# A scan and expert layer on one core: TensorE transposes of the identity, whose results nobody reads, at seven places

### Which function is being tuned?

```python
def layer(x, ...):                                    # x: (1, 2048, 128) float32
    x = x + attn(layernorm(x), ...)
    return x + ffn(layernorm(x), ...)

def attn(x, W_in, dw_weight, dw_bias, W_out, skip, dt_bias, theta_raw, k_raw):
    z, xc, dt_raw, bc = split(x @ W_in.T, [256, 512, 516])
    u = silu(causal_conv4(xc, dw_weight) + dw_bias)   # 4 heads of 64
    dt = clip(softplus(dt_raw + dt_bias), 1e-4, 0.1)
    By, Bv = split(l2norm(bc[..., 0, :]))             # 128 states each
    Cy, Cv = split(l2norm(bc[..., 1, :]))
    A, kdamp = (pi * sigmoid(theta_raw)) ** 2, 0.5 * sigmoid(k_raw)
    def step(y, v):                                   # along the 2048 tokens
        denom = 1 + dt * kdamp + dt ** 2 * A
        v = (v - dt * A * y + dt * u * Bv) / denom
        y = y + dt * v + dt * u * By
        return y, v, sum(y * Cy) + sum(v * Cv)
    o = scan(step)
    return ((o + skip * u) * silu(z)) @ W_out.T

def ffn(h, ...):                                      # 8 routed experts, 1 shared
    p = softmax(h @ router_w + router_b)
    weights = p where p is among the two largest, else 0
    shared = gelu(h @ sw1 + sb1) @ sw2 + sb2
    return shared + sum_e weights[e] * (gelu(h @ rw1[e] + rb1[e]) @ rw2[e] + rb2[e])
```

### What was edited?

`keep_busy` issues n transposes of the identity. They went into a corner of GV, and now go into the HB bank whose use comes next, behind the wait that this use has anyway. There are more of them in the first stage (22, 3 and 15 where there were 10, 1 and 7). New are: five behind each of VectorE's steps 14 to 31 of the first group, and only then the group's first two projections, which were issued ahead; three behind each of a group's first seven fills; four behind its first pair; and in the last tile of the first three groups five inside `tail`, between its first matmuls and its output, seven ahead of `op`, and five ahead of the second norm's transposes.

```diff
@@ -88,7 +88,9 @@
 (F_STATS, F_XN, F_XNT, F_LOGITS, F_EXP, F_LOG1P, F_ROWS, F_BCAST, F_LOG, F_SCAN, F_CENTRE) = (
     0, 2, 3, 5, 6, 7, 8, 9, 13, 15, 17)
 F_LOG_HEADS = F_BCAST + 1
-WARM = (10, 1, 7)
+WARM = (22, 3, 15)
+IDLE_STEP, PER_STEP, PER_FILL, AT_FIRST_PAIR = 14, 5, 3, 4
+AT_TAIL, AT_OUT, AT_NORM = 5, 7, 5
 
 
 def due(g, k, lag):
@@ -447,6 +449,8 @@
                 return HB[n % 2]
 
             def norm_T(kind, g):
+                if kind == LN2 and whole(g):
+                    keep_busy(AT_NORM)
                 pe.wait_ge(ln_xn, ln_index(kind, g) + 1)
                 hb = h_bank("xnT" if kind == LN1 else "xnT2", g)
                 for c in range(*(UNITS[g][1:] if kind == LN2 else (0, GT))):
@@ -483,8 +487,25 @@
 
             def keep_busy(n):
 
+                free = uses[0]
+                if free >= 2:
+                    pe.wait_ge(h_free, free - 1)
                 for _ in range(n):
-                    pe.transpose(GV[1][:, G_COLS], ident[:], ident[:])
+                    pe.transpose(HB[free % 2][:, 0:TS], ident[:], ident[:])
+
+            def first_pairs(g):
+
+                if g == 0:
+                    for i in range(IDLE_STEP, DS):
+                        pe.wait_ge(step, 3 * (i + 1))
+                        keep_busy(PER_STEP)
+                for q in range(2):
+                    proj(KP * g + q)
+                for n in range(1, FILL_OPS):
+                    pe.wait_ge(fill, FILL_OPS * g + n)
+                    keep_busy(PER_FILL)
+                pe.wait_ge(vc_done, KP * g + 1)
+                keep_busy(AT_FIRST_PAIR)
 
             def u_part(g, i, j, hb):
 
@@ -648,6 +669,8 @@
                         last = pe.matmul(RR[rows(h), (h // 2) * 2 * NS:(h // 2 + 1) * 2 * NS], u[:, head(h)],
                                          vts[(NH * tile + h) % 8], start=True, stop=True)
                     last.then_inc(r_done, 1)
+                if tile % GT == GT - 1 and tile < END:
+                    keep_busy(AT_TAIL)
                 pe.wait_ge(gm_done, NH * (tile + 1))
                 pe.wait_ge(xi_done, tile + 1)
 
@@ -677,6 +700,8 @@
             def op(tile):
 
                 g, c = divmod(tile, GT)
+                if c == GT - 1 and tile < END:
+                    keep_busy(AT_OUT)
                 pe.wait_ge(skip_done, g + 1)
                 pe.wait_ge(y1_done, tile + 1)
                 for i in range(2):
@@ -704,8 +729,7 @@
 
             pe.wait_ge(ld_f, LD_F)
             pe.wait_ge(ab_done, 1)
-            for q in range(2):
-                proj(q)
+            first_pairs(0)
             for g in range(NG):
                 for k in range(STEPS_OF[g]):
                     for tile in due(g, k, OUT):
@@ -750,8 +774,7 @@
                         if e:
                             expert_out(g, e - 1)
                     expert_out(g, NE)
-                    for q in range(2):
-                        proj(KP * (g + 1) + q)
+                    first_pairs(g + 1)
             norms_back(END)
             tail_T(END - 1)
             router(EARLY)
```

### What did one profiled run look like?

One profiled execution on the slowest core, in us unless ns is written; L12 is line 12 of the kernel. 1 busy time (PEld: TensorE's weight loads), 2 busy tenths in 40 slices (PEclk: granted clock), 3 DMA queues, 4 the chain that ended last, 5 costly groups with the idle time before them and its releaser, 6 DMA issues.

```text
span 543.7 us, 9589 instructions
## 1 busy us (share of the span) xinstructions
PE 438.9 (81%) x3238; PEld 353.5 (65%) x3238; DVE 460.0 (85%) x1275; ACT 256.2 (47%) x501; POOL 289.1 (53%) x367
## 2 busy tenths in 40 slices
PE   5850158996989968897799958898799977998997
PEld 4740147885757657685666757687575756786986
DVE  5699986989999997989999996998999997789542
ACT  1551226563475526453555624445547533434463
POOL 2017867768208757668406656675603766678100
PEclk9995559998999979999989998999999998999999
DMA  7500000000000010000000000000000000000000
GB/s 215 164 0 0 1 1 2 1 2 1 0 1 1 1 40 0 2 1 2 1 0 2 0 21 1 2 1 3 0 1 1 2 0 21 1 2 1 2 11 10
DMA packets 8434, 7.06 MB, mean 13 GB/s; under 512 B 1593, under 2 KB 7618, under 8 KB 8258
## 3 DMA queue, kind: packets, MB, share of 16 engines
q1 hardware_dynamic: 8386, 6.46, 4.0%
HBM read 5.41 MB, written 1.05 MB: 12 GB/s over the span
## 4 chain that ended last, share of the span: by engine, by line
DVE 40%; PE 31%; POOL 15%; issue 9%; ACT 3%; DMA 0%; SPq 0%; DVEq 0%; POOLq 0%; ACTq 0%
DVE tpA L1272 5%; DVE GV L1272 5%; DVE xr L1420 5%; PE HB L493 4%; POOL vt L1602 4%; PE BC L590 4%; DVE BC L1283 4%; POOL rinv L1637 3%; POOL big L1599 3%; PE HB L550 3%; PE GV L612 2%; DVE mm L1320 2%; DVE GV L1283 2%; PE HB L480 2%; PE RR L648 2%
## 5 line engine op out<-in xcount | busy, mean ns | idle before, releaser
L590 PE MATMUL BC<-xnT,winT 128*128 128x128 f32 x512 | 78.7, 303 | 52.6 <-ACT pr L901 29.7
L590 PEld LDWEIGHTS BC<-xnT,winT 128*128 128x128 f32 x512 | 69.3, 211 | 59.8 <-issue 30.7
L1599 POOL TENSOR_TENSOR big<-mm 128x256 f32<-128x256 f32 x64 | 50.1, 783 | 74.8 <-DVE mm L1320 74.7
L1622 POOL TENSOR_SCALAR uT<-uT,skipT 128x512 f32<-128x512 f32 x8 | 17.0, 2138 | 85.2 <-DVE w L1405 53.4
L1602 POOL TENSOR_TENSOR vt<-mm 128x256 f32<-128x256 f32 x64 | 58.0, 906 | 0.0
L542 PE MATMUL HB<-xnT,w 128*128 128x512 f32 x108 | 53.4, 619 | 3.1 <-ACT gtm L986 2.4
L923 ACT ACTIVATE big<-GV 128x256 f32<-128x256 f32 x60 | 23.1, 384 | 64.8 <-PE GV L615 63.6
L612 PE MATMUL GV<-big,vt 128*128 128x128 f32 x256 | 44.4, 299 | 10.5 <-POOL vt L1602 10.4
L1318 DVE TENSOR_TENSOR mm<-BC,pr 128x512 f32<-128x512 f32 x64 | 44.2, 690 | 8.1 <-POOL vt L1602 2.9
L1611 POOL TENSOR_TENSOR mm<-ab,pr 128x256 f32<-128x256 f32 x48 | 41.3, 881 | 17.8 <-ACT pr L901 17.8
L612 PEld LDWEIGHTS GV<-big,vt 128*128 128x128 f32 x256 | 36.4, 205 | 16.6 <-POOL vt L1602 14.2
(11 more groups left out here) (215 smaller groups left out, 1160.4 us busy)
## 6 DMA issues: line engine op xcount, KB each, us to landing
xr<-in_x SPq DMA_DIRECT2D x4, 256.0 KB, 4.8
winT<-in_w_inT SPq DMA_DIRECT2D x1, 1024.0 KB, 6.4
w<-in_rw SPq DMA_DIRECT2D x1, 1024.0 KB
out<-xr SPq DMA_DIRECT2D x3, 256.0 KB, 2.3
taps<-in_dw_wT SPq DMA_DIRECT2D x1, 512.0 KB, 3.7
w<-in_sw SPq DMA_DIRECT2D x2, 128.0 KB
out<-xr SPq DMA_DIRECT2D x2, 128.0 KB, 1.8
winT<-in_w_inT SPq DMA_DIRECT2D x1, 130.0 KB, 2.7
```

The lines of the kernel that those rows point to most:

```text
L590: last = pe.matmul(b[:, j * TS:(j + 1) * TS], winT[:, col:col + NS], xt, start=True, stop=True)
L1599: pool.tensor_tensor(wt[q % 8][:], m[:, 0], m[:, 3], ALU.add)
```

### How fast was the old version?

| what | value |
|---|---|
| median of 2 runs | 548.53 us |
| profiled execution | 545.48 us, span 543.7 us |
| mean granted TensorE clock | 0.936 |
| PE busy | 438.9 us (81%) |
| PE weight loads busy | 353.5 us (65%) |
| VectorE busy | 460.0 us (85%) |
| GpSimd busy | 289.1 us (53%) |
| ScalarE busy | 256.2 us (47%) |
| chain that ended last | VectorE 40%, PE 31%, GpSimd 15%, issue 9%, ScalarE 3% |

### What happened to the run time?

The kernel now needs 0.98% more time.

The changed kernel takes 554.61 us (median of 20 runs, 550.62 to 556.87) where the kernel before takes 549.97 us (19 runs, 545.47 to 554.77). The ratio is 1.0098, 95% interval 1.0069 to 1.0127: slower by about 5.4 us (the ratio is taken over the runs within 1.5% of a kernel's fastest, which leaves out the slowest runs of before; the two medians differ by 4.6 us). Executions of one kernel spread by almost 2% here, and the profiled execution of before (545.48 us) lies at the low end of its runs, that of after (556.69 us) near the high end. Their difference of 11.2 us is therefore too large; the traces are read stage by stage, and the stages are checked against the traces of the experiments.

A forecast was written before the change was run, and what follows sets the result against it. The prediction put TensorE on the path in the first stage and at groups' ends, with waits for GpSimd hiding most slow work at groups' starts: -3.3, +3.9, about -1.5 us, 1 us less, 547.5 us, range 543 to 552.5 us.

The forecast's parts named there:

- the first stage: Start of the kernel, which hangs on TensorE: 0.45 us saved in norm's transposes, half of logits' 1.87 and broadcasts' 3.78, 3.3 us together.
- the groups' ends: Gapless TensorE chain from output projection to router's logits: seven and five added transposes cost 1.3 us, 3.9 us in three groups.
- I count 0 to 0.5 us a group: Saving at each group's start, where half-clock work mostly lies off the path; about 1.5 us in the sum.
- the slow stretch: Group's start, half clock from 198 to 204.5 us: TensorE then waits 1.77 us for GpSimd, with the clock full when it ends.
- Five in the tail: Transposes added inside the last tile's tail: they fit into an idle 0.84 us, so add nothing.
- The way to slower that was named: First stage: identity transposes don't raise the clock; longer warm-up adds about 1 us, groups' ends 3.9 us, giving 553 us.

### Why was the prediction wrong?

The forecast was 547.5 us, 1 us less than before, in a range of 543 to 552.5 us: 3.3 us won in the first stage, 3.9 lost at the groups' ends, some 1.5 won at the groups' starts. The kernel takes 554.6 us, and is slower by 0.98% (0.69 to 1.27%), about 5.4 us. Two causes of about the same size make it slower, and only one of them was forecast. The transposes behind the fills (VectorE's last operations before a group's pairs) and the first pair move the clock's fall onto the path; added alone to the kernel before they gave 553.06 us, ratio 1.0065, 3.6 us. Those ahead of the last tile's projection and the second norm lengthen TensorE's chain, as forecast; added alone they gave 552.61 us, ratio 1.0069, 3.8 us. With both taken out of the changed kernel it takes 551.14 us, ratio 1.0010 (0.9954 to 1.0066).

- **The step that failed: "I count 0 to 0.5 us a group" at the groups' starts, a gain, of which the sum took the most, 1.5 us.** Measured is a loss of 3.6 us (1.6 to 5.6). That the slow stretch lay hidden behind GpSimd was right, and so there was nothing to win. But the prediction asked only what the warm clock would save there, and not where it would fall next. In the second group of the kernel before, TensorE ran two projections at half (2.08 us each) just ahead of its wait for GpSimd, and the clock was back for the work behind the wait. With the clock held up, the projections take 1.16 us; TensorE is through sooner, waits 2.68 us instead of 1.77, and in that wait the granted clock falls from 1.00 to 0.50. What comes then (products, two projections, sums, transposes) is work that VectorE waits for: 7.4 us instead of 4.9. The second group shows 2.5 us lost in each of three traces that have these transposes, and none in four that haven't. In the first and third group such a dip also came without them, or stayed away with them: over three groups it came in 7 of 9 starts with them and in 4 of 12 without.
- **What shows that it is the clock.** With 20 more transposes in TensorE's wait for GpSimd in each of the first three groups, so that TensorE hardly stands still, the granted clock stays at 1.00, the products take 0.71 us instead of 1.22, and the kernel takes 547.89 us, 7.5 us less than the changed one by the two ratios to before. If these transposes cost by standing in the queue, more of them would have cost more. The Trainium skill (TensorE: Matmul & The Clock Gate, "HAM oscillation — how this bites in real kernels") says that a wait between batches of matmuls can let the clock down, so that the next batch starts slow; the trace of the second group agrees, with 0.50 behind a wait of 2.68 us and 1.00 where the wait was filled. In the first group two traces show the clock at 1.00 behind an unfilled wait of 2.50 us, so the wait's length alone doesn't decide it.
- **Right: the groups' ends.** Seven and five transposes were put at 1.3 us a group, 3.9 us in all, since TensorE works without a gap there and VectorE idles for the logits at its end. Measured: 1.25 us a group, VectorE's idle time there 2.00 us instead of 0.85. Five in the tail were said to be free, and are: with them alone of the three the stretch is 27.95 us, as before.
- **The first stage, put at 3.3 us, gave 1.7 us in the changed kernel's trace.** Over the five traces with this first stage VectorE's steps start 1.7 to 3.0 us earlier than before. The transposes do raise the clock, but not at the same moment: behind the same 22 transposes the norm's four took 1.07 and 1.09 us (half) in two traces, with 1.7 and 1.8 us won, and 0.63 us (full) in three, with 2.9 to 3.0 us won. So the term was nearly right where the clock rose in time, and almost twice what came where it rose late. In all five the clock fell again during the broadcasts (to 0.50 from 16 us in the changed kernel). In the time this gain is not to be seen: the kernel that keeps it and drops both causes is at 1.0010, with an interval that would hold a gain of 2.5 us as well as a loss of 3.6 us.
- **The way to slower that was named** (the transposes don't warm the clock, 553 us) had the time almost right by luck: its reason was wrong, for they do warm it, in the first stage and at the fills.
- **Open.** The two causes alone add up to 7.4 us; less the 1.7 us won in the first stage that is 5.7, beside 5.4 measured, each to some 2 us either way. What decides whether the clock falls at a group's start is open. The first group's dip (16.9 us instead of 14.3 from the first to the sixth pair) came in three traces of the eight and not by the fills' transposes. Among those with the new first stage and the wait not filled, it came in the two whose first stage was late, and not in the two whose was early; no run shows whether the one causes the other.

### What carries over to other kernels?

Work that only keeps TensorE's clock up has to reach to the start of the work that the path needs. Where it was held up over a stretch that is hidden anyway, the low clock met the path's own work more often (in 7 starts of 9, for 4 of 12), and slow work that cost nothing became slow work that does. So read first what stands behind the low stretch and how long TensorE will stand still once it is faster (here 2.68 us instead of 1.77), and fill that wait or leave the low stretch where it is. Filler ahead of work on a gapless chain cost its full length here, some 0.11 us a transpose. And where a kernel's executions spread like these, one trace of a kernel isn't enough: read the same stage in several.

### What did the runs show of the hardware?

- A stretch at half clock can do no harm: behind two projections of 2.08 us in place of 1.16 the next wait was shorter (1.77 us for 2.68), and the clock was back for the work that counted. It wasn't always: in the first group of the kernel that had only the added transposes at the groups' ends the wait behind two such projections was 1.59 us, and the products still took 1.22 us instead of 0.71.
- Waits of the same length ended differently: behind 2.50 us the clock stood at 1.00 in two traces (products 0.71 us) and at 0.50 in the changed kernel's (1.22 us).
- The clock also fell while TensorE was busy: in the changed kernel it was granted 0.82 from 15 to 16 us and 0.50 from 16 to 18 us, and TensorE worked without a gap in these 3 us, on broadcasts, behind an idle 1.5 us that had ended at 14.0 us. What made it fall there was not tried.
- The column of the granted clock stands at 1.00 in the first 15 us, while the durations say half: the norm's transposes take 1.07 us at 7.9 us, and 0.60 us at 153.8 us.
- One program on one core spread from 545.47 to 554.77 us, and dips of the clock that cost 1.4 to 2.7 us came in some traces at places that the kernel had not touched.
